# Writing a convolved image pair to DRAM in three pieces, and reading back two of its channels, while its convolution still runs

## The edit

`OUT_STEPS` splits both pairs into three pieces. The first pair is written after 10, 14 and 18 chunks. While its convolution still runs, channels 2 and 3 of it are read back as far as written (`BELOW_XN`); channels 0 and 1 follow after its last chunk (`AFTER_XN`), then the last piece for all four channels. For the second pair, the write after 14 chunks is issued ahead of the read of half 0, and the write after 18 chunks ahead of the first read of half 1. Each write has a semaphore of its own for its pair and piece. Everything stays in the one queue of SyncE.

```diff
--- before.py
+++ after.py
@@ -178,11 +178,12 @@
 
 
 
-PARTS_OUT = [((NCR, 0, H * W, ((0, 0, FA), (1, 0, FA))),),
-             ((10, 0, 10 * CE, ((0, 0, FA),)),
-              (14, 10 * CE, 14 * CE, ((1, 0, 14 * CE - WR * W),)),
-              (NCR, 14 * CE, H * W, ((1, 14 * CE - WR * W, FA),)))]
-READS_A = sum(len(part[3]) for parts in PARTS_OUT for part in parts)
+OUT_STEPS = (10, 14, NCR)
+UP_TO = 14 * CE - WR * W
+BELOW_XN = [(0, 2, CG, 0, FA), (1, 2, CG, 0, UP_TO)]
+AFTER_XN = [(0, 0, 2, 0, FA), (1, 0, 2, 0, UP_TO)]
+FIRST_READS = len(BELOW_XN) + len(AFTER_XN) + 1
+READS_A = FIRST_READS + 3
 EARLY = [((0, 42), (49, 89)), ((2, 42), (51, 89))]
 LATE = [((42, 49), (89, 96)), ((0, 2), (42, 51), (89, 96))]
 READS_C = [len(EARLY[n]) + len(LATE[n]) for n in range(NPAIR)]
@@ -325,7 +326,7 @@
         s_t = sem("conv_product_ready")
         s_add = sem("conv_added")
         s_toa = sem("group_layout_loaded")
-        s_mid = sem("convolved_rows_written")
+        s_mid = [[sem(f"convolved_rows_written{n}_{k}") for k in range(3)] for n in range(NPAIR)]
         s_toc = [sem(f"channel_layout_loaded{n}") for n in range(NPAIR)]
         s_ab = sem("group_stats_ready")
         s_f = sem("normalised_ready")
@@ -406,15 +407,21 @@
             n = last - first
             return first + n * k // len(REST), first + n * (k + 1) // len(REST)
 
+        def by_channel(images):
+
+            return images.rearrange("(n i) c h w -> n (i c) (h w)", n=NPAIR)
+
+        def write(eng, L, n, k):
+
+            eng.wait_ge(s_add, CRED_ADD + CONVS * L + NCR * n + OUT_STEPS[k])
+            cols = slice((0, *OUT_STEPS)[k] * CE, OUT_STEPS[k] * CE)
+            eng.dma_start(by_channel(middle[L])[n, :, cols], xc[:, n, cols]).then_inc(s_mid[n][k], 16)
+
         @block.sync
         def _(sp):
             def by_group(images):
 
                 return images.rearrange("(n i) (g c) h w -> n (i g) c (h w)", n=NPAIR, c=CG)
-
-            def by_channel(images):
-
-                return images.rearrange("(n i) c h w -> n (i c) (h w)", n=NPAIR)
 
             def in_group(half, n):
 
@@ -431,7 +438,7 @@
             def load(n):
                 sp.dma_start(xc[:, n, :], x.rearrange("(n i) c h w -> n (i c) (h w)", n=NPAIR)[n]).then_inc(s_x[n], 16)
 
-            stores, written = [0], [0]
+            stores = [0]
             load(0)
             for L in range(LAYERS):
                 for n in range(2):
@@ -442,16 +449,31 @@
             load(1)
             for L in range(LAYERS):
 
-                for n in range(NPAIR):
-                    for done, first, last, reads in PARTS_OUT[n]:
-                        sp.wait_ge(s_add, CRED_ADD + CONVS * L + NCR * n + done)
-                        sp.dma_start(by_channel(middle[L])[n, :, first:last], xc[:, n, first:last]).then_inc(s_mid, 16)
-                        written[0] += 1
-                        sp.wait_ge(s_mid, 16 * written[0])
-                        for half, start, end in reads:
-                            at = half * WR * W
-                            sp.dma_start(in_group(half, n)[:, :, start:end],
-                                         by_group(middle[L])[n, :, :, at + start:at + end]).then_inc(s_toa, 16)
+                def read(n, half, c0, c1, start, end):
+
+                    at = half * WR * W
+                    sp.dma_start(in_group(half, n)[:, c0:c1, start:end],
+                                 by_group(middle[L])[n, :, c0:c1, at + start:at + end]).then_inc(s_toa, 16)
+
+                write(sp, L, 0, 0)
+                write(sp, L, 0, 1)
+                for k, place in enumerate(BELOW_XN):
+                    sp.wait_ge(s_mid[0][k], 16 * (L + 1))
+                    read(0, *place)
+                write(sp, L, 0, 2)
+                for place in AFTER_XN:
+                    read(0, *place)
+                sp.wait_ge(s_mid[0][2], 16 * (L + 1))
+                read(0, 1, 0, CG, UP_TO, FA)
+                write(sp, L, 1, 0)
+                write(sp, L, 1, 1)
+                sp.wait_ge(s_mid[1][0], 16 * (L + 1))
+                read(1, 0, 0, CG, 0, FA)
+                write(sp, L, 1, 2)
+                sp.wait_ge(s_mid[1][1], 16 * (L + 1))
+                read(1, 1, 0, CG, 0, UP_TO)
+                sp.wait_ge(s_mid[1][2], 16 * (L + 1))
+                read(1, 1, 0, CG, UP_TO, FA)
                 for c in range(CG):
                     sp.wait_ge(s_clamp, CG * L + c + 1)
                     sp.dma_start(kept[L][:, c * FA:(c + 1) * FA], shared[:, c * FA:(c + 1) * FA]).then_inc(s_kept[c], 16)
```

## The program it belongs to

```python
    def _L0_conv_ref(x, offsets, tumor_center, kernel_w, kernel_b):
        ...
        kern = jnp.einsum('bchw,fc->bfhw', x, kernel_w) + kernel_b[None, :, None, None]
        kern = kern.reshape(B, O, K, H, W)
        out = jnp.einsum('bchw,bokhw->bohw', x, kern)
        return out

    def _L1_conv_ref(feature):
        ...
        motif = patches.reshape(B, G, Cg * 9, L).reshape(B, G, 9, Cg, L)
        ...
        nn_idx = jnp.argmin(d2, axis=-1)
        u_max = jnp.max(nn_idx, axis=-1)
        ...
        term = jnp.floor(motif * motif_nn * c_max[..., None, None] / Cg)
        ...
        out_ser = motif * batch_mask + term
        ...
        return out.reshape(B, C, H, W)
    ...
    x = x + _L0_conv_ref(_gn(x), L0_conv_offsets, L0_conv_tumor_center, L0_conv_kernel_w, L0_conv_kernel_b)
    x = x + _L1_conv_ref(_gn(x))
    x = x + _L2_conv_ref(_gn(x), L2_conv_offsets, L2_conv_tumor_center, L2_conv_kernel_w, L2_conv_kernel_b)
    x = x + _L3_conv_ref(_gn(x))
```

## Baseline

| what | value |
|---|---|
| median of 3 runs | 1377.04 us (1376.99 to 1377.32) |
| profiled execution | 1379.26 us, span 1377.5 us |
| busy DVE / ACT / PE / POOL | 1163.9 / 815.6 / 791.0 / 477.6 us |
| queue of SyncE (q1) | 11664 packets, 96.02 MB, 22.4% of 16 engines |
| share of the chain that ended last: DMA | 20% |
| of it `convolved<-shared` (the writes and what they queue behind) | 7% |

### Profiler output for the unedited kernel

How to read it: one execution, slowest core, us unless ns; L and a number is a source line. 1 busy time by engine, 2 the same in 40 slices (tenths; PEclk the granted TensorE clock), 3 DMA queues, 4 the chain that set the end, 5 groups by cost and what they waited for, 6 DMA issues and landing times.

```text
span 1377.5 us, 11560 instructions
## 1 busy us (share of the span) xinstructions
PE 791.0 (57%) x3126; PEld 408.7 (30%) x3126; DVE 1163.9 (84%) x1419; ACT 815.6 (59%) x645; POOL 477.6 (35%) x501
## 2 busy tenths in 40 slices
PE   0666049999136555555507750699980555565554
PEld 0222024444013333333303320344440233333332
DVE  5788189988879998999758881999796999989995
ACT  0442056337368897999603511644472898979993
POOL 2545033040054543454205541320400554435540
PEclk9998569999668999999958985899995799989997
DMA  7029700003143337333930396000033233363354
GB/s 288 0 109 240 195 10 0 0 0 140 79 142 90 103 90 204 102 92 106 322 124 1 146 234 175 0 0 0 1 140 160 81 100 97 107 188 97 96 140 113
DMA packets 21771, 148.40 MB, mean 108 GB/s; under 512 B 5616, under 2 KB 6512, under 8 KB 17648
## 3 DMA queue, kind: packets, MB, share of 16 engines
q1 hardware_dynamic: 11664, 96.02, 22.4%
q0 software_dynamic: 10080, 52.08, 13.2%
HBM read 90.68 MB, written 57.02 MB: 107 GB/s over the span
## 4 chain that ended last, share of the span: by engine, by line
DVE 33%; PE 23%; DMA 20%; issue 14%; ACT 6%; DVEq 2%; POOL 1%; SPq 0%; ACTq 0%; POOLq 0%
PE banks L1216 11%; DVE work L385 10%; DMA work<-factors,where 10%; DMA convolved<-shared 7%; PE banks L1180 5%; PE banks L1252 4%; DVE work L1005 3%; DVE work L1100 3%; PE banks L1229 3%; DVE act_a L1112 3%; DVE shared L992 2%; DVE shared L957 2%; DVE work L1104 2%; ACT shared L759 2%; ACT work L757 2%
## 5 line engine op out<-in xcount | busy, mean ns | idle before, releaser
L385 DVE SCALAR_TENSOR_TENSOR work<-work,weight,shared 128x2016 f32<-128x2016 f32 (+2 forms) x252 | 398.2, 1606 | 41.3 <-POOL work L627 32.7
L614 POOL DMA_INDIRECT work<-factors,where x126 | 252.7, 2005 | 398.7 <-DVE work L385 240.4
L783 ACT ACTIVATE work<-work 128x2016 int16<-128x2016 f32 x168 | 314.9, 1876 | 101.4 <-DVE work L385 101.4
L1252 PE MATMUL banks<-work,by_half 128*128 128x336 f16 x1008 | 191.3, 331 | 293.5 <-DVE work L1100 171.3
L1005 DVE CUSTOM_DVE_ANT_1 work<-shared 128x4418 uint8<-128x4418 f32 (+2 forms) x56 | 265.9, 4804 | 0.1
L787 ACT ACTIVATE work<-work 128x2016 f16<-128x2016 int8 x112 | 210.9, 1883 | 3.6
L1252 PEld LDWEIGHTS banks<-work,by_half 128*128 128x128 f16 x1008 | 92.5, 104 | 386.6 <-DVE work L1100 204.4
L1252 PE MATMUL banks<-work,by 128*128 128x336 f16 x1008 | 185.3, 324 | 0.0
L1216 PE MATMUL banks<-shared,ident 128*128 128x470 f32 x240 | 112.3, 550 | 94.5 <-DVE shared L957 83.9
L1252 PEld LDWEIGHTS banks<-work,by 128*128 128x128 f16 x1008 | 104.4, 104 | 54.4
L567 POOL TENSOR_TENSOR shared<-shared,work 128x512 f32 (+1 forms) x72 | 91.9, 1280 | 75.9 <-DVE work L897 75.9
(11 more groups left out here) (160 smaller groups left out, 978.2 us busy)
## 6 DMA issues: line engine op xcount, KB each, us to landing
factors<-shared SPq DMA_DIRECT2D x8, 2352.0 KB, 7.0
act_a<-convolved SPq DMA_DIRECT2D x6, 2352.0 KB, 14.5
shared<-in_x_dram SPq DMA_DIRECT2D x2, 4608.0 KB, 19.0
convolved<-shared SPq DMA_DIRECT2D x2, 4608.0 KB, 12.9
first_layer<-act_a SPq DMA_DIRECT2D x6, 1008.0 KB, 11.4
out_dram<-act_a SPq DMA_DIRECT2D x6, 1008.0 KB, 11.4
convolved<-shared SPq DMA_DIRECT2D x2, 2560.0 KB, 24.7
convolved<-shared SPq DMA_DIRECT2D x4, 1024.0 KB, 13.3
```

Of the source, the lines that this page charges most:

```text
L385: eng.scalar_tensor_tensor(out=pt[:, m % NBUF, k0:k1 + 1, :], in0=wins, scalar=weight[:, j:j + 1], in1=f, op0=ALU.mult, op1=ALU.mult).then ...
L614: pool.indirect_dma_start(nb[:, n % NSLOT, at:at + size], None, kept[L].rearrange("p (e o) -> (p e) o", o=1), IndirectOffsetOnAxis(where[: ...
L783: act.activation(first.bitcast(I16), pt[:, m % NBUF].rearrange("p k e -> p (k e)"), ACT.Copy, bias=-0.5, scale=2.0).then_inc(s_q, 1)
L1252: ins = pe.matmul(banks[:, 2 * c + h, 0:HB], lhs[:, :], part.bitcast(F16)[:, at:at + HB], start=(K * ki + k == 0 and lhs is by_half), stop ...
```

## Measured

Faster: a run takes 3.1% less time than it did.

The kernel went from 1377.01 us to 1334.91 us (median of 4 runs, 1332.46 to 1335.59): ratio 0.9691, 95% interval 0.9674 to 0.9708, 42.1 us less. The spans of the two profiled executions, 1377.5 and 1333.2 us, differ by 44.3 us; the profiled execution of the kernel before took 2.2 us more than its median.

What follows compares the result with a forecast made beforehand. The one DMA queue was taken to bound the kernel where the change acts; the last read landing at about 155 instead of 175.4 us saves 20.3 us per layer, 40.5 in two: 1337 us, 8 in 10 between 1329 and 1347.

Steps and rivals of the forecast that it cites:

- the first pair's transfers no longer stand ahead of the second pair's first write: Per layer: that write, due at 114.78 us, finds the queue empty; last read lands at about 155 us instead of 175.4.
- the one queue bounds this part: Second pair's transfers before the norm: only DMA from 114.78 to 175.4 us; DVE idles 27.63 us for the last read.
- the first pair would be done at 113 us and the queue be empty at the second pair's tenth chunk: After the first pair's last chunk at 94.22 us, 1024 KB of writes and 2864 KB of reads remain: 2.9 + 15.4 us.
- 38.2 us of transfers and 2 us of gaps follow: From 114.78 us: 4608 KB of writes (12.9 us), 4704 KB of reads (25.3 us), some 2 us of latency and gaps.
- the price of the transfers: In SyncE's queue: writes go at 357 KB/us and reads at 186 KB/us.
- the second pair's order would bring nothing: Second pair's transfers: no gain counted; reads issued a little later than possible, behind waits for its 14th and 18th chunk.
- the queue would still have work while SyncE waits for the second pair's 14th chunk: Second pair's reads wait behind its 14th and 18th chunk, but the queue should still have work; no cost given.
- DMA traffic beside the first pair's convolution does not slow it: First pair's convolution: rejects the strongest counter-case, 21 us slower per layer, cancelling the gain and ending at 1379 us.

## Looking back

### Why the prediction was right, and where its sum erred

The forecast was 1337 us, between 1329 and 1347; 1334.91 us were measured. The main cause is the one forecast: the first pair's transfers no longer stand ahead of the second pair's first write. With the first pair's change alone the kernel took 1339.78 us against 1377.49 before, 37.7 us less; with the second pair's new order alone it took 1362.48, 15.0 us less; with both, 42.1 us less. Most of the first part's gain is that the first pair is written early: with the changed kernel's early writes and new order, but all reads of the first pair behind its last write, 1340.00 us were measured, 37.5 us less; the early reads add the rest. The two gains overlap, since both take away idle time of the same queue; how is said below.

Five stretches of the first layer after the change (a row has the stretch, its length, the busy time of PE, PEld, DVE, ACT and POOL with their instructions; the last three numbers of a row are granted clock, busy share of the DMA engines, and GB/s). They are reads of the first pair alone, the second pair's first write alone, the hole behind it, a read of the second pair alone, and the whole from the second pair's first write to the norm. The two rows behind them are the issues of SyncE at that hole:

```profile
108.00:112.00 4.00, 4.00 (x11) 1.83 (x10) 3.93 (x9) 1.20 (x2) 2.99 (x3) 1.00 1.01 205
...
118.00:121.00 3.00, 3.00 (x10) 1.33 (x8) 2.76 (x11) 0.77 (x2) 0.81 (x2) 1.00 1.01 430
...
122.00:124.00 2.00, 2.00 (x6) 0.84 (x5) 1.93 (x4) 0.60 (x1) 2.00 (x3) 1.00 0.04 8
...
132.00:136.00 4.00, 0.00 (x0) 0.00 (x0) 4.00 (x12) 0.00 (x0) 0.00 (x0) 0.50 1.06 216
...
115.40:153.80 38.40, 14.62 (x41) 7.54 (x40) 26.13 (x73) 4.75 (x9) 10.02 (x9) 0.70 0.90 249
```

```profile
123.46 0.33 SPq L418 DMA_DIRECT2D convolved<-shared  x1
123.83 0.53 SPq L455 DMA_DIRECT2D act_a<-convolved  x1
```

Step by step:

- That the one queue bounds this part: right. DVE idled 27.63 us for the last read before the change, and 5.27 us after. A second queue alone does not lift this bound: with one of the reads issued by ScalarE from a queue of its own, the part got 1.2 us shorter (37.2 us against 38.4), no more. In that run the reads into the two halves of `act_a` still went one after the other, so it does not show what both at once would give. The Trainium skill, page "DMA: Bandwidth & Descriptors", section "Issuing engines are not separate DMA queues", says that transfers run on the same 16 engines whoever starts them; that run agrees.
- That the first pair would be done at 113 us and the queue be empty at the second pair's tenth chunk: right. The share of the DMA engines was 1.01 from 108 to 112 us, and 0.04 from there to 115 us.
- That 38.2 us of transfers and 2 us of gaps follow: right in the total (40.2 forecast, 38.4 measured), wrong in both terms. By the busy shares, the work was 0.90 x 38.4 = 34.6 us, and the gaps were 3.8 us. The mis-sized term is the price of the transfers, of writes as well as reads. Writes were put at 357 KB/us, from issue to landing, and reads at 186 KB/us, from a stretch in which the engines were not always busy. Rows with a share near 1 give the price itself: 430 GB/s (420 KB/us) for a write and 205 GB/s (200 KB/us) for reads (216 GB/s in a row whose share reads 1.06). By these prices the 4608 KB of writes need 11.0 us instead of 12.9, and the 4704 KB of reads 23.5 instead of 25.3; together 34.5, the measured work. The error in the prices partly covered that of the gaps. Where they did not cancel, it showed: with the first pair's reads all put behind its last write, 1340.00 us were measured and 1353 expected.
- That the second pair's order would bring nothing: it was given no gain, and has one. The forecast counted its waits as a possible delay only. The changed kernel against the one with the old order takes 4.4 us less from tenth chunk to norm in the first layer (38.4 against 42.8) and 4.9 in the second (38.6 against 43.5). In the first layer all of it is idle time of the DMA engines: the share rose from 0.81 of 42.8 us (8.1 us idle) to 0.90 of 38.4 (3.8 us idle), with 34.7 and 34.6 us of work. In the whole time only 4.4 us of these 9.3 show (gains of 42.1 and 37.7 us); the other stretches of the program took less time in the run with the old order, which is not explained.
- That the queue would still have work while SyncE waits for the second pair's 14th chunk: wrong, at a cost of at most 0.9 us. The first write, issued at 115.43 us, moved its last bytes by 122 us and landed some 7.5 us after its issue. SyncE stood at the write behind it, for which the 14th chunk was ready only at 123.46 us, and could issue the read of the landed piece no earlier than 123.83. From 122 to 124 us the share was 0.04.
- That DMA traffic beside the first pair's convolution does not slow it: right. From the second chunk's addition to the eighteenth's, 38.31 us passed before (54.62 to 92.93) and 38.34 after (55.10 to 93.44), with the transfers running beside it from 70.26 us on.

So the sum as measured, for the first layer (by shares that are given to a hundredth, so good to some 0.3 us): before, the stretch from 107.5 us to the norm lasted 68.0 us at a share of 0.85, which is 57.8 us of DMA work and 10.2 of idle time. After, 34.6 us of work are left behind 115.4 us. That is 23.2 us of work moved ahead, less the 7.9 us by which this stretch now starts later, 15.3 us. Idle time fell from 10.2 to 3.8 us, 6.4 us. Together 21.7 us, the measured shift of the norm in the first layer (175.52 to 153.84). From the first layer's norm to the second's, another 22.6 us went; 20.9 of them between the second layer's tenth chunk and its norm (59.5 us before, 38.6 after). Of the other 1.6 us, 0.7 lie in TensorE's first 36 matmuls behind the first norm (16.97 us before, 16.26 after), which start at the low level of the clock (granted 0.50, so 1.2 GHz) in both; the rest is not explained.

The two parts of the change overlap by 37.7 + 15.0 - 42.1 = 10.6 us by the medians. From tenth chunk to norm the traces show 5.4 of them: the new order shortens this part by 7.2 and 7.6 us in the two layers when it is the only change, and by 4.4 and 4.9 when the first pair's transfers are out of the way as well. One reason can be read off. With the new order alone, the second pair's first write still stands behind the first pair's reads and lands at 139.9 us. The next write, in the queue since 122.71 us, fills the hole behind it (share 0.89 from 138 to 140 us, against 0.08 in the kernel before). In the changed kernel the first write ends before the 14th chunk is ready, so nothing can be issued into the hole from 122 to 124 us. The other 5 us of the overlap lie outside this part and are not explained.

### What to carry to other kernels

Where a queue is the bound, look at the busy share of the DMA engines in each stretch and split its time into work and idle; the two are cured by different means, and a price taken from a stretch with gaps is wrong when the gaps go. Bytes moved ahead are worth only what they take out of the queue behind the next point at which it would be empty anyway. And in a write-then-read chain through DRAM, issue the next independent write before waiting for the last one, each on its own semaphore: here that alone gave 15.0 us of 1377, and 4.4 us on top of the other part. It fills the hole only where the next write's data is ready by then.

### What the runs showed of the hardware that was not expected

A read into `act_a` cost twice as much as a write of the same size out of `shared`, with the DMA engines fully busy in both: 205 GB/s (108 to 112 us, share 1.01) against 430 GB/s (118 to 121 us, share 1.01). It is not that it is a read. Two rows of the changed kernel show both directions the other way round: a read from DRAM onto all 128 partitions (`shared<-first_layer`, 655 to 660 us) ran at 434 GB/s, and a write to DRAM out of `act_a` (`out_dram<-act_a`, 1292 to 1296 us) at 200 GB/s, each with nothing else moving:

```profile
655.00:660.00 5.00, 3.26 (x22) 2.07 (x23) 4.16 (x5) 4.97 (x3) 0.00 (x0) 1.00 1.01 434
1292.00:1296.00 4.00, 2.46 (x18) 1.49 (x17) 4.00 (x5) 2.40 (x2) 1.87 (x4) 1.00 0.99 200
```

So a busy share near 1 does not show this loss; the GB/s beside it do. The load of the input onto all 128 partitions, in the kernel before, ran at 408 GB/s:

```profile
8.00:12.00 4.00, 0.00 (x0) 0.00 (x0) 0.00 (x0) 0.00 (x0) 3.21 (x19) 1.00 0.95 408
```

The slow transfers, reads and writes, each touch 32 partitions (every second one) of one half (64 partitions) of `act_a`. The Trainium skill, page "SBUF — State Buffer", section "Door 1: The DMA port swizzle (why `[64,N]` ≈ `[32,N]`)", says that partitions 0 to 63 reach only half of the memory's 16 DMA ports, with an asymptote of about 218 GB/s, and all 128 reach 436. The two rates here lie close to these. No run here varied the partitions of one transfer alone, so the cause is argued and not shown.

Between the last bytes of a write and the first of a read that waits for it, some 3 us passed with almost nothing moved. In the kernel before, the share was 0.08 from 138 to 140 us, SyncE saw the write landed and issued the read at 140.04, and from 140 to 141 us the share was still 0.00. The Trainium skill, page "DMA: Bandwidth & Descriptors", section "Anatomy of one DMA — SWDGE (gpsimd) path", puts most of about 2 us down to the confirmation that the write has landed. That section treats another way of issuing than SyncE's; the 2 us up to the landing here are of that size.
